# Windowed attention: scores in four 64x64 tiles, keys normalised ahead, query norms in the exponential's scale

### What does this kernel compute?

```python
def l2norm(t):
    return t / jnp.clip(jnp.linalg.norm(t, axis=-1, keepdims=True), 1e-12)

def rotary_xpos(q, k):
    ...
    q = q * cos * scale + rotate_half(q) * sin * scale
    k = k * cos / scale + rotate_half(k) * sin / scale

def _layer(x, wqkv, qs, ksc, wo, ...):
    qkv = shift_token(x) @ wqkv
    q, k, v = ...                          # 8 heads of 64
    q = l2norm(q) * qs
    k = l2norm(k) * ksc
    q, k = rotary_xpos(q, k)
    # each window of 64 queries sees its own 64 keys and the 64 before them
    sim = jnp.where(mask, -big, einsum(8 * q, k))
    attn = softmax(sim)
    x = x + (attn @ v) @ wo
    ...                                    # gated feed-forward block
```

### What was edited?

- Scores: the stationary of head half h and window w now goes to the quarter (rows h, columns w) of the array, so that the four quarters take part; a PSUM bank holds one head half of all four pairs, and the mask is laid out anew.
- Two pairs of score banks (2, 3 and 5, 7) take turns; the masks of the next tile are written ahead. The transposed probabilities go through one bank instead of two, and the values through one instead of two.
- Keys are multiplied by their inverse norm where DVE saves them from PSUM. The inverse norm of each tile is made then and there by Ln and Exp on ACT, together with that of the queries of two tiles before. Squares of q move from ACT to POOL; the sums of squares are two reductions of 512 elements instead of one of 1024.
- Queries are left unnormalised: their inverse norm is the scale of the exponential, and DVE multiplies the negated maximum by it. The normalising pass in the attention falls away.
- The tables are scaled for four tiles at a time; the cosine product has two buffers.

```diff
-                    act.wait_ge(s_proj, 3 * T + 1)
-                    after(act, s_ss, T - 1)
-                    act_fn(sq[:, u, 0:INNER], ps[:, 3 * u, :], ACT.Square).then_inc(s_sq, 1)
+                    after(act, s_ssk, T - 1)
+                    act_fn(sq[:, u, INNER:2 * INNER], ps[:, 3 * u + 1, :], ACT.Square).then_inc(s_sqk, 1)
+                    act.wait_ge(s_proj, 3 * T + 2)
                     act_fn(qk[:, 0:INNER], ps[:, 3 * u, :], ACT.Copy).then_inc(s_qs, 1)
+                    inverse_norms(rn[:, t], t + 1)
                     act.wait_ge(s_proj, 3 * T + 3)
...
                     act_fn(v_tmp[:, u, :], ps[:, 3 * u + 2, :],
                            ACT.Copy).then_inc(s_vsv, 1)
-                    act.wait_ge(s_ks, T + 1)
-                    act_fn(sq[:, u, INNER:2 * INNER], qk[:, INNER:2 * INNER], ACT.Square).then_inc(s_sq, 1)
-                def root(n):
-                    tiles = QK_NORM_PARTS[n]
-                    act.wait_ge(s_nm, 2 * l + n + 1)
-                    act_fn(ssm[:, tiles], ssm[:, tiles], ACT.Sqrt).then_inc(s_nq, 1)
+                def inverse_norms(row, n):
+                    act.wait_ge(s_nm, (TILES + 1) * l + n)
+                    act_fn(row, row, ACT.Ln).then_inc(s_nl, 1)
+                    act.wait_ge(s_nl, (TILES + 1) * l + n)
+                    act_fn(row, row, ACT.Exp, scale=-0.5).then_inc(s_nr, 1)
...
+                def square_q(t, u):                                   # POOL
+                    T = TILES * l + t
+                    pool.wait_ge(s_qs, T + 1)
+                    after(pool, s_ss, T - 1)
+                    q = qk_all[:, t, 0:HEADS, :].rearrange("p h d -> p (h d)")
+                    g.tensor_tensor(sq[:, u, 0:INNER], q, q, ALU.mult).then_inc(s_sq, 1)
...
-                    dve.wait_ge(s_proj, 3 * T + 2)
-                    v.tensor_copy(qk_all[:, bass.ds(t, 1), HEADS:2 * HEADS, :].rearrange("p o h d -> p (o h d)"),
-                                  ps[:, 3 * u + 1, :]).then_inc(s_ks, 1)
+                    dve.wait_ge(s_proj, 3 * T + 1)
+                    dve.wait_ge(s_nr, (TILES + 1) * l + t + 1)
+                    v.tensor_tensor(qk_all[:, t, HEADS:2 * HEADS, :], ps[:, 3 * u + 1, :].rearrange("p (h d) -> p h d", d=DH),
+                                    rn[:, t, 1, :, None].to_broadcast([P, HEADS, DH]), ALU.mult).then_inc(s_ks, 1)
...
                 def project(t, u):                                    # DVE
...
                         stage_low(l, t + 1, 1 - u)
+                    sum_k(t, u)
+                    dve.wait_ge(s_ssk, TILES * l + t + 1)
+                    after(dve, s_ss, TILES * l + t - 1 if t >= 2 else 0)
+                    clip(rn[:, t], ss[:, t], t + 1)
+                    if t:
+                        sum_q(t - 1, 1 - u)
                     save_k(t, u)
-                        sum_squares(t - 1, 1 - u)
...
-                def normalise(t, T):
-                    after(dve, s_tc, T)
-                    after(dve, s_ts, 2 * T)
-                    v.tensor_tensor(qn, qk_all[:, bass.ds(t, 1), :, :].rearrange("p o h d -> p (o h) d"),
-                                    rn[:, bass.ds(t, 1), :].rearrange("p o h -> p (o h)")[:, :, None].to_broadcast([P, 2 * HEADS, DH]),
-                                    ALU.mult).then_inc(s_qn, 1)
...
-                    for b in range(2):
-                        for g in (2 * b, 2 * b + 1):
-                            for w, keys in enumerate((even, odd)):
-                                c = 256 * (g % 2) + P * w
-                                for h0, h1 in HALVES:
-                                    ins = mm(ps[h0:h1, 2 + b, c:c + P], qt[h0:h1, g, w], keys[h0:h1, g],
-                                             start=False, stop=True, skip_group_check=True)
-                        ins.then_inc(s_s, 1)
+                    for g in range(PAIRS):
+                        for b, (h0, h1) in enumerate(HALVES):
+                            for (w0, w1), w, keys in zip(HALVES, range(2), (even, odd)):
+                                ins = mm(ps[w0:w1, score_bank(u, b), P * g:P * (g + 1)], qt[h0:h1, g, w], keys[h0:h1, g],
+                                         start=False, stop=True, skip_group_check=True)
+                            if g == PAIRS - 1:
+                                ins.then_inc(s_s, 1)
...
-                        act_fn(sc[u][:, P * c:P * (c + 1)], ps[:, 2 + c // 4, P * (c % 4):P * (c % 4 + 1)], ACT.Exp,
-                               bias=smax[:, c:c + 1], accum_out=ssum[:, c:c + 1]).then_inc(s_exp, 1)
+                        act_fn(sc[u][:, P * c:P * (c + 1)], ps[:, score_bank(u, b), P * g:P * (g + 1)], ACT.Exp,
+                               bias=sbias[:, u, c:c + 1], scale=rn[:, t + 2, 0, 2 * g + b:2 * g + b + 1],
+                               accum_out=ssum[:, c:c + 1]).then_inc(s_exp, 1)
...
+                        v.tensor_tensor(sbias[:, u, part], smax[:, u, part],
+                                        rn[:, t + 2, 0].rearrange("p (g b) -> p b g", b=2)[:, b], ALU.mult).then_inc(s_bias, 1)
...
-                def scale_tables(t):
-                    row = bass.ds(t, 1)
-                    cos, sin = (scaled[:, c, :, row, :].rearrange("p s o d -> p s (o d)") for c in range(2))
-                    g.tensor_tensor(cos, cos, qkscale[:, l], ALU.mult).then_inc(s_scaled, 1)
+                def scale_cos(c):
+                    rows = slice(CHUNK * c, CHUNK * (c + 1))
+                    v = scaled[:, 0, :, rows, :]
+                    g.tensor_tensor(v, v, qkscale[:, l][:, :, None, :].to_broadcast([P, 2, CHUNK, DH]),
+                                    ALU.mult).then_inc(s_scaled, 1)
...
```

More of the change, by code:

```diff
@@ L100, in build @@
         v_dram = nc.dram_tensor("v_dram", (TILES, P, INNER), F, kind="Internal").ap()
-        ss = sb("ss", [P, TILES, 2 * HEADS])
-        ssm = sb("ssm", [P, TILES, 2 * HEADS])
-        rn = sb("rn", [P, TILES, 2 * HEADS])
+        ss, rn = (sb(n, [P, TILES + 2, 2, HEADS]) for n in ("ss", "rn"))
         big = sb("big", [P, 7 * 1024])
@@ L324, in _ @@
                 chain(g.memset(m[:], 0.0))
[L325 to L335, removed]
+                for w, (a, b) in enumerate(HALVES):
+                    for half in range(2):
+                        own = half == w
+                        v = m[a:b, :, half, :]
+                        chain(g.affine_select(out=v, in_=v, compare_op=ALU.is_ge, fill=NEG_RAW, base=0,
+                                              pattern=[[0, PAIRS], [-1 if own else 1, WINDOW]],
+                                              channel_multiplier=1 if own else -1))
+            chain(g.memset(mask2_first[0:64, :, 1, :], NEG_RAW))
+            chain(g.memset(ss[:], 1.0))
             for buffer in (kring, vm):
@@ L397, in scale_tables, with scale_sin @@
+                def scale_sin(c):
+                    rows = slice(CHUNK * c, CHUNK * (c + 1))
                     for h in range(2):
                         o, i = slice(32 * h, 32 * h + 32), slice(32 * (1 - h), 32 * (1 - h) + 32)
[L399 to L404, removed]
@@ L421, in _ @@
-                for t in range(2):
-                    front(t, TILES * l + t)
-                    scale_tables(t + 3)
+                        v = scaled[:, 1, :, rows, o]
+                        g.tensor_tensor(v, v, qkscale[:, l, :, i][:, :, None, :].to_broadcast([P, 2, CHUNK, 32]),
+                                        ALU.mult).then_inc(s_scaled, 1)
+                def square_q(t, u):
[4 more added lines that the diff above has]
+                    g.tensor_tensor(sq[:, u, 0:INNER], q, q, ALU.mult).then_inc(s_sq, 1)
@@ new lines, in front @@
+                def front(t, T, u):
+                    pool.wait_ge(s_scaled, 3 * (TILES // CHUNK * l + t // CHUNK + 1))
+                    pool.wait_ge(s_qs, T + 1)
+                    pool.wait_ge(s_ks, T + 1)
+                    after(pool, s_tt, 2 * (T - 1))
+                    g.tensor_tensor(tc[u].rearrange("p (s h) d -> p s h d", s=2), qk_all[:, t].rearrange("p (s h) d -> p s h d", s=2),
+                                    scaled[:, 0, :, t:t + 1, :].to_broadcast([P, 2, HEADS, DH]),
+                                    ALU.mult).then_inc(s_tc, 1)
@@ new lines, in _ @@
+                for t in range(4):
+                    stage_h(t, t % 2)
+                if l:
+                    pool.wait_ge(s_s, 2 * TILES * l)
+                    g.memset(kring[:, :, 3, :], 0.0).then_inc(s_kz, 1)
+                for t in range(TILES):
+                    square_q(t, t % 2)
+                    if t + 4 < TILES:
+                        stage_h(t + 4, t % 2)
+                    if t == TILES - 4:
+                        pool.wait_ge(s_tab, 64 * (l + 1))
+                        scale_cos(0)
+                    if t == TILES - 3:
+                        scale_sin(0)
+                    if t >= TILES - 2:
```

(190 more changed lines are left out.)

110 lines of the change are left out of this document (50 added, 60 removed).

### Where does the old version spend its time?

The page is one execution under the profiler, slowest core; times in us unless marked ns, Lnnn a source line. Parts: engine busy times, 40 slices in busy tenths (PEclk is TensorE's granted clock), DMA queues, the critical chain, the costliest instruction groups (busy, mean ns, idle before and its releaser), DMA issues. The chain is left out here.

```text
span 586.2 us, 11856 instructions
## 1 busy us (share of the span) xinstructions
PE 502.5 (86%) x4405; PEld 413.0 (70%) x4405; DVE 416.7 (71%) x694; ACT 338.7 (58%) x969; POOL 283.3 (48%) x270
## 2 busy tenths in 40 slices
PE   6598999997896899999995969966999999986842
PEld 3367788885685789999873747855899998855531
DVE  1445644547899888888834697997988889517697
ACT  2315333333894676667667547965766676676431
POOL 7721000000135699998652110246899997333340
PEclk9859999997997899999998998998999999997986
DMA  8400000005535022222273001330122222200002
GB/s 293 116 1 2 0 1 1 1 1 100 159 136 154 2 75 74 75 77 84 73 150 52 1 1 73 126 139 16 37 77 83 85 86 74 67 7 1 0 0 72
DMA packets 42181, 37.67 MB, mean 64 GB/s; under 512 B 21987, under 2 KB 28429, under 8 KB 42125
## 3 DMA queue, kind: packets, MB, share of 16 engines
q1 hardware_dynamic: 42124, 36.92, 21.8%
HBM read 27.47 MB, written 9.44 MB: 63 GB/s over the span
## 5 line engine op out<-in xcount | busy, mean ns | idle before, releaser
L842 ACT ACTIVATE big<-ps,smax 128x128 f32<-128x128 f32 x256 | 90.1, 377 | 71.5 <-DVE smax L1121 71.2
L417 POOL TENSOR_TENSOR big<-big,scaled 128x1024 f32<-128x1024 f32 x32 | 87.4, 2732 | 31.1 <-PE ps L614 17.9
L613 PE MATMUL ps<-ident,big 128*128 128x128 f32 x256 | 62.5, 289 | 11.4 <-DVE big L1114 9.4
L432 POOL TENSOR_TENSOR big<-big,sinv 128x1024 f32<-128x1024 f32 x32 | 60.6, 1895 | 21.7 <-DVE sinv L1127 15.4
L635 PEld LDWEIGHTS ps<-kring,qt 64*64 64x64 f32 x1024 | 58.7, 139 | 15.8 <-issue 12.7
L635 PE MATMUL ps<-kring,qt 64*64 64x128 f32 x1024 | 66.6, 282 | 1.6 <-ACT qt L833 1.4
L1121 DVE TENSOR_REDUCE smax<-ps 128x4 f32<-128x512 f32 x64 | 43.5, 688 | 27.4 <-PE ps L635 27.3
L842 ACT ACTIVATION_READ_ACCUMULATOR big<-ps,smax 128x1 f32 x256 | 55.2, 216 | 0.0
L1103 DVE TENSOR_TENSOR big<-qk_all,rn 128x1024 f32<-128x1024 f32 x32 | 51.9, 1622 | 0.8
L389 POOL CAST hs_hi<-x 128x128 fp32r<-128x128 f32 x16 | 4.7, 299 | 91.8 <-DVE x L994 61.8
L613 PEld LDWEIGHTS ps<-ident,big 128*128 128x128 f32 x256 | 37.4, 146 | 15.1 <-issue 10.9
(11 more groups left out here) (161 smaller groups left out, 1370.4 us busy)
## 6 DMA issues: line engine op xcount, KB each, us to landing
v_dram<-v_tmp SPq DMA_DIRECT2D x32, 256.0 KB, 2.0
vs<-v_dram SPq DMA_DIRECT2D x32, 256.0 KB, 2.9
vm<-v_dram SPq DMA_DIRECT2D x62, 128.0 KB, 3.1
scaled<-in_xpos SPq DMA_DIRECT2D x8, 512.0 KB, 7.1
qk_all<-in_rope SPq DMA_DIRECT2D x4, 512.0 KB, 7.8
wqkv<-in_w_qkv SPq DMA_DIRECT2D x2, 768.0 KB, 7.2
scaled<-in_x SPq DMA_DIRECT2D x4, 256.0 KB, 4.8
out<-qk_all SPq DMA_DIRECT2D x4, 256.0 KB, 2.3
```

The lines of the kernel that those rows point to most:

```text
L417: g.tensor_tensor(tc.rearrange("p (s h) d -> p s h d", s=2), qn.rearrange("p (s h) d -> p s h d", s=2), scaled[:, 0, :, bass.ds(t, 1), :]. ...
L432: g.tensor_tensor(pr.rearrange("p (b k) -> p b k", b=8), sc[u].rearrange("p (b k) -> p b k", b=8), sinv[:, :, None].to_broadcast([P, 8, P] ...
L613: mm(ps[:, bank, P * g:P * (g + 1)], cos[:, c:c + P], ident[:], is_transpose=True, start=True, stop=False)
L842: act_fn(sc[u][:, P * c:P * (c + 1)], ps[:, 2 + c // 4, P * (c % 4):P * (c % 4 + 1)], ACT.Exp, bias=smax[:, c:c + 1], accum_out=ssum[:, c: ...
```

### How fast was the old version?

| what | before |
|---|---|
| median of 3 runs (lowest to highest) | 586.54 us (585.15 to 588.01) |
| the profiled execution's own time, its span | 587.97 us, 586.2 us |
| busy over the span: PE, DVE, ACT, POOL | 502.5, 416.7, 338.7, 283.3 us |
| projection, layer 0, 160 to 180 us: PE, DVE, ACT, POOL busy | 17.86, 19.55, 18.97, 6.53 of 20 us |
| attention, layer 0, 240 to 260 us: PE, DVE, ACT, POOL busy | 20.00, 16.62, 14.41, 20.00 of 20 us |
| between the two, 180 to 200 us: PE, DVE, ACT, POOL busy | 14.65, 18.21, 8.93, 12.72 of 20 us |

### Faster or slower?

The edit cost 13.6% of the run time.

The changed kernel takes 664.64 us, median of 4 runs (663.95 to 665.04), against 585.85 us before (581.15 to 588.01, 4 runs): a ratio of 1.136, 95% interval 1.1321 to 1.1398. It is slower by 78.8 us.

What follows compares the result with a forecast made beforehand. Prediction: an ACT and DVE loop with table loads bounds the projection at 5.2 us a tile, PE the attention at about 6.4; 586.5 + 98 - 21 - 10 = 653 us, shaded to 650, range 607 to 675.

Steps and rivals of the forecast that it cites:

- The projection becomes the slow stage by its table loads: Projection: Ln and Exp of every tile each load a table, 1.28 us each time, giving 5.2 us a tile, about 2.1 before.
- The size of that term: Projection: 32 tiles, each longer by 3.1 us, add about 98 us.
- the 5.2: Projection, us a tile: v copy 0.5, k square 0.6, sum 0.6, clip 0.15, Ln and Exp with loads 1.5 each, hand-overs 0.3.
- the forecast's loop: Projection: serial chain over ACT and DVE, 5.2 us a tile, hidden by nothing since the next square stands behind the Exp.
- PE as the limit of the attention: Attention: with work taken from PE, POOL and DVE, PE binds at about 6.4 us a tile; 32 tiles save some 21 us.
- The joint between the stages: Between projection and attention: without its normalising, the joint saves another 10 us.
- The way to the other side: Projection: one kept table set makes the pair cost 0.4 us, 2.8 us a tile, kernel near 575 us; faster by over 0.5%: 0.14.

### Why was the prediction right, and where its sizes were off?

The main cause, outright: the inverse norm of each tile is made by an Ln and an Exp on ACT, and each of the two loads a table, 68 loads of 1.283 us, 87.2 us of ACT in the stage where ACT then sets the pace. With one load per layer in their place, of a set that holds both functions, and no arithmetic changed, the kernel took 614.2 us in place of 664.6. Point by point:

- **The projection becomes the slow stage by its table loads: right, and so was the reading that gave it.** The feed-forward block of the kernel before has a batch of Lns and behind it a batch of Exps per layer, and there each of the two batches loaded a table (four loads of 1283 ns). Carried over to a pair per tile this gives the loss. The Trainium skill, page "ScalarE: Activation LUTs", section "Table sets: the hidden batching unit", says that ln followed by exp needs one load, since one set holds both. The traces of both kernels disagree as long as the loads are placed automatically (two loads per pair), and the trace with that set named by hand agrees.
- **The size of that term: too large.** The forecast was +98 us (32 tiles, 5.2 us in place of 2.1); the two projections took 64.6 us more, from first tile to last 4.38 us a tile in place of 2.23. The larger part of the miss is the 5.2. The wrong step was to put DVE's sum and clip, and the hand-overs, in series with ACT's loads, as a loop over ACT and DVE. Sum and clip are hidden beneath ACT's copy of q, which the forecast's loop left out, and the Ln's load, which starts before the clip does. The loop is ACT alone (three moves 0.48 us apart, two loads, two small operations of 0.22), busy 19.73 of 20 us. The rest of the miss is that 2.1 us was the pace of the steadiest stretch before, not of the whole stage, and that 30 steps were measured for the 32 of the forecast. (The rows that the forecast names give 2.2 us by themselves, nine reductions in 20 us, and 7.5 us for the attention, eight tiles in 60 us; its 2.1 and 7.1 are the steady steps of the trace, 2.10 and 7.07.)
- **PE as the limit of the attention at about 6.4 us a tile, -21 us: wrong, +8.7 us measured.** The work did fall as said: the scores from 66.6 to 35.6 us of PE (1.11 us a tile), the table scaling to a quarter of its operations, the normalising pass to nothing. The step that failed was to take PE as the next limit and not to price what the change put into the loop scores, maximum, exponential. Two things went in: a bias product on DVE, whose 128x4 numbers took 0.16 to 1.69 us, mean 1.03 (66.2 us in all), and a scale operand, which made each of 256 exponentials 475 ns in place of 377. With a one-source reciprocal of the same shape in the product's place the kernel took 643.4 us (-21.2); without the scale operand 654.9 us (-9.8, part of it from bias products that fell by 6.7 us). With the reciprocal and the single table load together PE did set the pace, at 6.50 us in undisturbed tiles, and the stage was 10.5 us faster than before: half of the forecast gain.
- **Why so small a product takes 1 us.** It ends when POOL's operation ends. Of the 64 products in the changed kernel's trace, 56 took 0.59 to 1.69 us, and each of them ended 14 to 20 ns after an operation of POOL; the other eight took 0.161 to 0.164 us, and POOL had nothing under way. Not every DVE operation is held up so: the reciprocal in the product's place took 177 to 180 ns all 64 times, with POOL at work beside 60 of them, and the normalised save of k, which has one source in PSUM, 691 to 693 ns, with POOL at work beside 30 of 32. But having one source does not by itself spare an operation: the clip of the sums of squares (128x16, one source, in SBUF) took 0.30 to 1.69 us in 12 of 34 cases, and ended 27 to 32 ns after an operation of POOL each time. The Trainium skill, page "SBUF — State Buffer", section "Who interferes with whom", calls such contention an exclusive lock on the port pair that DVE and GpSimd share; these rows agree with that, though no run here shows the ports themselves.
- **The joint between the stages, another -10 us: -3.0 us measured** (start of the projection's last group of products to the first score, both layers: 19.9 us before, 16.9 after). The other parts of the kernel, which were not in the sum, came out 6.2 us longer, 1.0 us of it ahead of the first projection; that is no more than these parts differ among the changed kernel and its two edits of the attention (277.2 to 284.8 us), which leave them alone, so it is not put down to the change.
- **The way to the other side, 575 us with one set for both functions: the direction was shown wrong.** With that set pinned the kernel takes 614.2 us, still 5% slower than before. The forecast 2.8 us a tile in the projection was about right (87.9 us for the two stages, 2.8 a tile from first tile to last); what was wrong is again the attention's gain. With the bias product out of the way too it is 597.4 us, still 11 us above the kernel before: the projection is 18.5 us longer than before and the attention 10.5 us shorter.

So the direction and the range held, and the direction for the reason given. That the time came so near is luck, by errors that cancel: the forecast had 33 us too much for the projection, and against it 30 us too much gain in the attention, 7 us too much gain in the joints, and nothing for the 6 us by which the other parts differed.

### What carries over to other kernels?

Before putting a chain of two small functions into a per-tile loop of ScalarE, look in the trace for table loads at the same pair elsewhere in the kernel; where there are two, either batch the tiles (as the kernel before did, with one Sqrt per lot) or name a set that holds both. When work is taken from the engines that are full, write down the loop that then decides, with every new operation in it, before crediting the gain; here two tiny additions to the loop outweighed what had been removed. A small operation of VectorE on SBUF can cost what GpSimd is doing at that moment, not what its shape says: look in the trace whether its long cases end with an operation of GpSimd. Here the 128x4 product of two SBUF sources and the 128x16 clip did so, the 128x4 reciprocal did not.

### What did the runs show of the hardware that was not expected?

- A 128x4 product on DVE took up to 1.69 us while POOL ran tensor products; the reciprocal in its place 0.18 us. A 128x16 clip with one source was held up as well (0.17 us undisturbed, up to 1.69 us). Taking the product away did not take the whole wait away: the sine products, also of two SBUF sources, grew from 62.4 to 89.1 us over the span.
- A per-partition scale on the exponential costs 98 ns an instruction (377 to 475 ns; 382 without it). The Trainium skill, page "ScalarE: Activation LUTs", section "What ACT_TABLE_LOAD costs", gives about 93 ns for each such operand, and the traces agree within 5 ns.
- A table load need not wait with the function that it serves: in the changed projection it began at 172.55 us, while the clip that the Ln waits for ran from 172.80 to 172.97. So it hides a wait for DVE. Not every load ran ahead so: in the kernel before, the load for the first attention exponential began at 186.90 us in layer 0, 3.9 us before its exponential, but in layer 1 only after 3.99 us of idle time, once DVE's maximum was done.
- The first product of the projection began at 141.9 us in the changed kernel, at 136.7 with the reciprocal and at 142.2 without the scale operand, though these kernels do not differ ahead of it. Differences of a few us between profiled spans are therefore not read.
